# Collecting the routing marks behind later products, and turning the first expert tiles between the last shared products

## The diff under test

TensorE collects the marks of tiles 4 to 7 no longer in `shared_front(2, 1)`, but one behind each of the four products of `shared_back(1)`; 8 to 11 move from `shared_back(1)` to `shared_front(3, 0)`, and 12 to 15 from `shared_front(3, 0)` to `shared_front(3, 1)`. The transposes of the first two expert tiles (`turn_x(0)`, `turn_x(1)`) move from before the last `shared_back` to behind its second and third product, and on ScalarE the copies of these transposes (`hi_x`) move from before the last four evictions to behind the first and the second of them. VectorE's program and all tiles and buffers stay.

```diff
-        def shared_back(pe, b, marks=()):
+        def shared_back(pe, b, behind=lambda tt: None):
...
                 mm.then_inc(down_done, 1)
-                for k in marks[tt:tt + 1]:
-                    mark(pe, k)
+                behind(tt)
...
             shared_front(pe, 2, 0, ((0, 1), (2, 3)))
-            shared_front(pe, 2, 1, ((4, 5), (6, 7)))
-            shared_back(pe, 1, (8, 9, 10, 11))
-            shared_front(pe, 3, 0, ((12, 13), (14, 15)))
-            shared_front(pe, 3, 1)
+            shared_front(pe, 2, 1)
+            shared_back(pe, 1, lambda tt: mark(pe, TT + tt))
+            shared_front(pe, 3, 0, ((8, 9), (10, 11)))
+            shared_front(pe, 3, 1, ((12, 13), (14, 15)))
             shared_back(pe, 2)
 
-        def last_rows(pe):
-            shared_back(pe, B - 1)
+        def last_rows(pe, behind):
+            shared_back(pe, B - 1, behind)
 
-        def last_evictions(act):
-            for t in range(3 * TT, NT):
-                evict(act, t)
+        def last_evictions(act, behind):
+            for tt in range(TT):
+                evict(act, (B - 1) * TT + tt)
+                behind(tt)
...
-            hi_x(0)
-            hi_x(1)
-            last_evictions(act)
+            last_evictions(act, lambda tt: hi_x(tt) if tt < 2 else None)
...
-            turn_x(0)
-            turn_x(1)
-            last_rows(pe)
+            last_rows(pe, lambda tt: turn_x(tt - 1) if tt in (1, 2) else None)
```

## The program it belongs to

```python
logits = x @ gate_w.T                                  # 2048 tokens, 16 experts
scores = sigmoid(logits)
_, topk_idx = top_k(scores + expert_bias, 4)
topk_w = take(scores, topk_idx); topk_w /= sum(topk_w)
combine = zeros((T, E)).at[arange(T)[:, None], topk_idx].set(topk_w)
for e in range(16):
    acc += combine[:, e, None] * (silu(x @ w_gate[e].T) * (x @ w_up[e].T)) @ w_down[e].T
shared = (silu(x @ sw_gate.T) * (x @ sw_up.T)) @ sw_down.T
out = layernorm(x + acc + shared)
```

## Baseline

| | us |
|---|---|
| time, median of 3 | 1449.95 |
| lowest, highest | 1443.52, 1451.45 |
| the profiled execution's own time | 1446.43 |
| its span | 1444.7 |
| TensorE (PE) busy in it | 1301.5 (90%) |
| VectorE (DVE) busy | 837.1 (58%) |
| ScalarE (ACT) busy | 710.3 (49%) |
| GpSimd (POOL) busy | 378.7 (26%) |

### Its profile

How to read it: one execution, slowest core, us unless ns; L and a number is a source line. 1 busy time by engine, 2 the same in 40 slices (tenths; PEclk the granted TensorE clock), 3 DMA queues, 4 the chain that set the end, 5 groups by cost and what they waited for, 6 DMA issues and landing times. The chain is left out here.

```text
span 1444.7 us, 22221 instructions
## 1 busy us (share of the span) xinstructions
PE 1301.5 (90%) x7473; PEld 1034.2 (72%) x7473; DVE 837.1 (58%) x1770; ACT 710.3 (49%) x1590; POOL 378.7 (26%) x487
## 2 busy tenths in 40 slices
PE   5899999999999758999999997989999999899970
PEld 4666776767666447888888886777888887788850
DVE  6777677677767466675767656693333333233327
ACT  4788578578857624453544533313333333333324
POOL 0234223234222310000101000101554554465530
PEclk9999999999999879999999998999999999999995
DMA  5311211211110045577777574336979998986548
GB/s 189 117 52 45 74 62 70 73 46 58 68 45 1 1 151 187 197 262 261 245 244 247 203 261 172 150 121 223 289 194 326 234 257 272 280 217 116 108 70 333
DMA packets 91067, 235.59 MB, mean 163 GB/s; under 512 B 10632, under 2 KB 47500, under 8 KB 86224
## 3 DMA queue, kind: packets, MB, share of 16 engines
q1 hardware_dynamic: 73120, 188.96, 36.6%
q0 software_dynamic: 17840, 45.22, 15.0%
HBM read 146.20 MB, written 87.95 MB: 162 GB/s over the span
## 5 line engine op out<-in xcount | busy, mean ns | idle before, releaser
L2024 PE MATMUL e_both_ps<-e_w,e_x_t 128*128 x948 | 240.6, 402 | 0.0
L2024 PEld LDWEIGHTS e_both_ps<-e_w,e_x_t 128*128 128x128 f32 x948 | 172.5, 189 | 35.9
L513 PE MATMUL proj_ps<-wqkv,x_sp 128*128 128x384 f32 x768 | 172.4, 354 | 10.7 <-DVE wqkv L381 10.6
L1890 POOL DMA_INDIRECT acc_rows<-e_y,token_row x79 | 125.1, 1584 | 171.6 <-DMA acc_rows<-e_y,token_row 96.2
L1203 PE MATMUL c_score_ps<-ct,x_t 128*128 128x402 f32 x768 | 159.7, 362 | 0.0
L1226 PE MATMUL c_out_ps<-cr,weigh_t 128*128 128x512 f32 (+1 forms) x624 | 149.9, 397 | 1.4 <-DVE weigh_t L1033 1.4
L1203 PEld LDWEIGHTS c_score_ps<-ct,x_t 128*128 128x128 f32 x768 | 142.0, 196 | 5.6 <-issue 4.3
L264 POOL TENSOR_SCALAR_AFFINE_SELECT p_t<-p_t 128x128 f32<-128x128 f32 x256 | 87.3, 353 | 219.3 <-ACT p_t L358 215.4
L1959 DVE TENSOR_TENSOR e_x_t<-e_turn_ps,e_x_t 128x512 fp32r<-128x512 f32 x79 | 54.6, 692 | 152.0 <-ACT e_x_t L1921 152.0
L513 PEld LDWEIGHTS proj_ps<-wqkv,x_sp 128*128 128x128 f32 x768 | 130.8, 193 | 12.4 <-issue 11.0
L1226 PEld LDWEIGHTS c_out_ps<-cr,weigh_t 128*128 128x128 f32 (+1 forms) x624 | 115.8, 188 | 28.8 <-issue 1.7
(11 more groups left out here) (232 smaller groups left out, 2255.2 us busy)
## 6 DMA issues: line engine op xcount, KB each, us to landing
e_w<-w_split SPq DMA_DIRECT2D x15, 3072.0 KB, 12.9
w_split<-c_piece SPq DMA_DIRECT2D x96, 384.0 KB, 3.9
c_piece<-w_experts SPq DMA_DIRECT2D x96, 192.0 KB, 4.1
raw<-ctxT SPq DMA_DIRECT2D x16, 800.5 KB, 4.3
w_split<-rows SPq DMA_DIRECT2D x24, 512.0 KB, 3.4
raw<-ctx_rows SPq DMA_DIRECT2D x16, 768.0 KB, 4.8
acc_rows<-rows SPq DMA_DIRECT2D x8, 1024.0 KB, 8.5
rows<-w_experts SPq DMA_DIRECT2D x24, 256.0 KB, 2.6
```

What stands on the lines that cost most here:

```text
L513: mm = nc.tensor.matmul(proj_ps[:, tt, 0:GW], x_sp[:, xs, c, tt * P:(tt + 1) * P], wqkv[:, ws, c, hg * GW:(hg + 1) * GW], start=(c == 0 an ...
L1890: nc.gpsimd.indirect_dma_start(acc[m % 2], bass.IndirectOffsetOnAxis(ap=token_row[:, 1, m:m + 1], axis=0), y[:, m % YB, :], None, compute_ ...
L2024: mm = nc.tensor.matmul(both_ps[:, m % 2, :], x_t[:, m % 2, xs, c * P:(c + 1) * P], weights(slot, ws, c * GU, (c + 1) * GU), start=(c == 0 ...
```

## A guess before measuring

TensorE was taken to set the pace and bound the expert tiles. Savings of 3.5 + 2.6 + 0.8 = 6.9 us, less about 0.9 us given back, net about 6 us: 1444.0 us, with 8 chances in 10 for 1437 to 1451 us.

## Timing with the edit

About level: a run takes 0.36% less time than it did.

The kernel after takes 1443.21 us (median of 20 runs, 1438.34 to 1449.22), the kernel before 1448.35 us over the same series (20 runs, 1443.52 to 1454.29). The ratio is 0.9964 with a 95% interval of 0.9951 to 0.9977: 5.2 us less. The interval leaves out 1, so the kernel is faster, but by less than 0.5%.

What follows compares the result with a forecast made beforehand.

Steps and rivals of the forecast that it cites:

- The gain at the marks: From the up product of batch 2 on: collecting the marks later saves 3.5 + 2.6 + 0.8 = 6.9 us.
- a later wait: TensorE's wait of 0.83 us for later marks: it goes, since VectorE stays ahead of them.
- The clock's term: After the idle time at mark 4, granted clock 0.50: slow matmuls and marks cost about 2.6 us, which the change saves.
- The price of the new order: At the wait for h of batch 3: transposes become work on the path, the 2.94 us wait stays whole, about 0.9 us more.
- the bad case: Strongest way to the other side: the bare 2.9 us wait halves the clock, about 3 us; with the rest absorbed, 1452 us.
- The claim that what TensorE saves before its first expert product reaches the end: TensorE bounds the expert tiles too, so time saved before them reaches the end unless DMA takes it back.
- The rival, that weight loads and scatters absorb it: In the expert stage: weight loads and scatters absorb the rest of the gain and shift by a few us.
- The row gathers of the first expert tiles: They start only some 3 us earlier, but their turn stands two products later: no wait expected.
- The reason given for the clock: In the wait for h of batch 3: 0.89 us of transposes kept the granted clock at 1.00 before.

## Looking back

### Why the prediction was right

- The main cause of the gain is that TensorE now collects the marks (for each token tile four small matmuls, on matrices that VectorE makes one tile after the other) behind work that doesn't need them, when VectorE has made them. Above all, marks 4 to 7 come behind the down products of batch 1 and no longer in the middle of the up product of batch 2, where TensorE had stood idle for 3.54 us and then run at half the clock. With the marks moved and the transposes left in their old place the kernel took 0.9955 of the time of before, about 6.5 us less; with the transposes moved and the marks left alone it took 1.002, about 2.9 us more. The whole change gave 0.9964, about 5.2 us less. The prediction said 1444.0 us and put the likeliest outcome within 0.5%; it measured 1443.21 us.
- The gain at the marks was undersized: I said 6.9 us, as 3.5 for the wait, 2.6 for the clock after it and 0.8 for a later wait. From the first up product to the first down product of batch 2 the trace went from 35.32 to 27.23 us, which is 8.09 us. A kernel that fills the waits at marks 4 and 5 with products that nothing uses, and so keeps the clock at 1.00 and wins nothing else, got 2.18 us of it, so by these traces the clock's share was 2.2 us and the waits' 5.9. I had left out the wait between marks 4 and 5: at full clock TensorE has room there for products of 0.95 us in all, while the 0.35 us that the trace of before shows as idle is short because the marks themselves ran at half the clock. That is 0.95 of the 1.6 us by which the waits were too small. The rest is that the two waits which I did count cost 3.71 and 1.01 us from start to start, and 0.24 us for work cut into more pieces. The wait of 1.01 us, behind mark 12, is won by collecting marks 12 to 15 later. The clock's term was too large by 0.4 us.
- The price of the new order was undersized too: I said 0.9 us more, for transposes that no longer hide in the wait for h of batch 3 (the values that VectorE makes for the last four shared products). The trace has 2.61 us: 0.95 for the transposes, as forecast, 0.10 in the wait, and 1.56 for the clock. With the wait bare (2.95 us) the granted clock fell to 0.67 and 0.56, which on its two levels of 1.2 and 2.4 GHz is a stretch mostly at the lower one, and the two products behind took 2.35 and 2.46 us where they took 1.65 and 1.52 before. That step of the sum failed: I kept the fall of the clock for the bad case, at about 3 us, and it came, at about half that price. With 12 unused products in that wait the two took 1.66 and 1.53 us and the stage was 1.56 us shorter, although the 3 MB weight load ran beside them as before.
- The two errors, 1.2 us more won and 1.7 us more given back, nearly cancel: about 6 us net were forecast, 5.48 us are in the trace. That the sum came so close is in part luck. So is the time itself: 1444.0 is 6 us below 1449.95 us, the median of three runs of before, and over twenty runs that is 1448.35.
- The claim that what TensorE saves before its first expert product reaches the end held. In six variants the stage, from the first gate product of batch 2 to the first expert product, changed by -7.0 to +2.4 us and the kernel by -6.7 to +2.9 us, with the one inside the interval of the other. The rival, that weight loads and scatters absorb it, falls; the intervals reach 2 to 3 us to either side, so the loss of a microsecond or two on the way wouldn't show.
- The row gathers of the first expert tiles held nothing up, as forecast. Even with the transposes in their old place, and all before them 8 us shorter, TensorE waited 0.25 us for them, inside the wait for h.
- The reason given for the clock, that the transposes in the wait had kept it at 1.00, isn't a rule. With the same transposes in the same wait it stayed up in the trace of before and with the waits at both marks filled (1.65 us for the first product behind), and fell in two others: with the marks alone moved (2.42 us) and with only the wait at mark 4 filled (2.93 us). With the wait bare it fell in both traces (2.35 us after, 2.93 us with the transposes alone moved). So some runs of before may pay there too, and single traces can't say how many.
- The Trainium skill, page "TensorE: Matmul & The Clock Gate", section "Part 1: The HAM clock gate", says that the throttled state is the default and that activity releases it. The clock of 1.00 behind the filled wait for h, and behind both filled waits at the marks, agrees with that. The same section of the Trainium skill says that at a kernel's start the number of slow matmuls changes from run to run. The two falls in four traces with the same transposes are in the middle of a kernel and in four programs, with one trace of each, so that one program varies in this way isn't shown.

### What to carry to other kernels

Where an engine that sets the pace waits in the middle of a run of products for something small that another engine makes one by one, collect it behind work that doesn't need it: the time won is the wait plus what the clock loses after it, here 5.9 and 2.2 us. Before moving small work out of a later wait, ask what that wait then does: here the transposes cost 0.95 us on the path, and after the bare wait the clock cost another 1.56 us. And add up all the gaps at one spot, since an idle time read beside slow matmuls is too short.

### What was not expected of the hardware

- Filling 3.3 us of the wait at mark 4 did not save the clock: it fell later, after a stretch of 2.2 us in which TensorE was busy for 1.09 us, and the twelve up matmuls took 4.59 us. With 15 products there and three more between marks 4 and 5 they took 2.99 us; whether fewer would do wasn't tried, and each is one trace.
- The busy time just before doesn't tell by itself whether the clock falls. In the wait for h of batch 3, with the same transposes in it, TensorE was busy for 1.02 us of 3.0 us in two kernels, at a granted clock of 1.00 in both. Behind it the clock was 0.50 where only the wait at mark 4 had been filled (998.70 to 1001.50), and 1.00 where both waits at the marks had been (997.70 to 999.30).
- A fall of the clock behind that wait cost 1.3 to 1.7 us in each of the four traces that show one, about half of the 3 us that I had put on it. The price is read from the piece between the first of the last shared products and the first expert product, set against the trace with the same order of work that kept its clock: 8.08 and 7.84 us against 6.52, 7.22 and 7.10 against 5.57.
- A weight load at over 400 GB/s beside the matmuls cost nothing that these rows show: at a clock of 1.00 six products took 1.66 and 1.53 us beside 413 GB/s, against 1.62 and 1.52 us for the down products of batch 2. The first of the two stands behind a wait, and in before, too, the first one there took 1.65 us.
